# Two expert first layers side by side: a second PSUM bank for the unit's second tile, and a new order of TensorE's, ScalarE's and VectorE's work within a step

**Trace summary.** The page is one execution under the profiler, slowest core; times in us unless marked ns, Lnnn a source line. Parts: engine busy times, 40 slices in busy tenths (PEclk is TensorE's granted clock), DMA queues, the critical chain, the costliest instruction groups (busy, mean ns, idle before and its releaser), DMA issues.

```text
span 1183.2 us, 29397 instructions
## 1 busy us (share of the span) xinstructions
PE 1093.5 (92%) x9344; PEld 952.5 (81%) x9344; DVE 733.2 (62%) x3362; ACT 848.8 (72%) x3086; POOL 584.6 (49%) x562
## 2 busy tenths in 40 slices
PE   3777988898899999999999999999999999999996
PEld 2676877787788888888888888888888888888885
DVE  6554676457666665656666566665666656566662
ACT  2555756666578777787877878787787777878784
POOL 2312215876346666666666654355445544444532
PEclk9798989999999999999999999999999999999998
DMA  9455422331012222222221222322222222222213
GB/s 235 139 170 156 130 64 51 94 79 22 19 33 35 40 27 35 38 40 37 37 31 28 40 42 39 104 37 30 34 39 40 39 35 37 28 34 39 39 17 88
DMA packets 91316, 68.02 MB, mean 57 GB/s; under 512 B 17858, under 2 KB 84837, under 8 KB 91022
## 3 DMA queue, kind: packets, MB, share of 16 engines
q0 software_dynamic: 38208, 23.38, 15.4%
q1 hardware_dynamic: 44638, 38.57, 10.8%
q10 hardware_dynamic: 8320, 4.19, 1.4%
HBM read 39.45 MB, written 35.01 MB: 63 GB/s over the span
## 4 chain that ended last, share of the span: by engine, by line
PE 78%; ACT 6%; issue 6%; DVE 5%; POOL 2%; DMA 2%; SPq 0%; POOLq 0%; ACTq 0%; DVEq 0%
PE p_o L910 14%; PE p_sa L855 8%; PE p_acc L924 8%; PE p_h L756 6%; PE p_v L756 5%; PE p_v L758 4%; PE p_v L757 4%; PE p_sk L860 4%; PE p_h L757 4%; PE p_h L758 4%; ACT probs L658 4%; PE p_sb L855 3%; PE p_qk L983 3%; PE p_qk L756 2%; PE p_qk L757 2%
## 5 line engine op out<-in xcount | busy, mean ns | idle before, releaser
L658 ACT ACTIVATE probs<-masked_s,neg_max 128x256 f32<-128x256 f32 (+1 forms) x1024 | 454.2, 447 | 113.0 <-DVE neg_max L1226 112.8
L560 POOL DMA_INDIRECT sum_dram<-yu,slots x144 | 228.8, 1589 | 278.7 <-DMA sum_dram<-yu,slots 149.3
L1261 DVE TENSOR_TENSOR hgl<-p_h,h 128x256 f32<-128x256 f32 x208 | 88.4, 425 | 313.1 <-ACT h L678 313.0
L910 PE MATMUL p_o<-probs,vs 128*64 128x256 f32 (+1 forms) x2048 | 198.6, 337 | 4.5 <-DVE vs L1244 2.4
L658 ACT ACTIVATION_READ_ACCUMULATOR probs<-masked_s,neg_max 128x1 f32 x1024 | 196.5, 192 | 0.0
L910 PEld LDWEIGHTS p_o<-probs,vs 128*64 128x64 f32 x2048 | 129.9, 139 | 61.1 <-issue 11.4
L860 PE MATMUL p_sk<-qk 64*128 64x128 f32 x1024 | 174.0, 292 | 0.0
L547 POOL DMA_INDIRECT xu<-xn_dram,slots x144 | 143.3, 995 | 55.2 <-issue 42.6
L855 PE MATMUL p_sa<-qk 64*128 64x256 f32 x512 | 148.7, 412 | 15.0 <-issue 14.6
L536 POOL DMA_INDIRECT slots_dram<-pairs,slot_row x128 | 125.9, 983 | 70.2 <-issue 37.7
L682 ACT ACTIVATE th<-gmin 128x256 f32<-128x256 f32 x104 | 43.3, 417 | 155.3 <-DVE gmin L1265 155.3
(11 more groups left out here) (198 smaller groups left out, 2732.5 us busy)
## 6 DMA issues: line engine op xcount, KB each, us to landing
xnT_dram<-xnT SPq DMA_DIRECT2D x32, 256.0 KB, 2.6
xT<-xnT_dram SPq DMA_DIRECT2D x30, 256.0 KB
xg<-in_L_attn_source SPq DMA_DIRECT2D x16, 256.0 KB, 3.0
xs<-in_L_attn_source ACTq DMA_DIRECT2D x8, 512.0 KB, 7.0
xn_dram<-xg SPq DMA_DIRECT2D x16, 256.0 KB, 3.3
sum_dram<-yout POOLq DMA_DIRECT2D x32, 128.0 KB
xu<-xn_dram,slots POOLq DMA_INDIRECT x144
sum_dram<-yu,slots POOLq DMA_INDIRECT x144
```

What stands on the lines that cost most here:

```text
L560: pool.indirect_dma_start(out=sum_dram[:, :], out_offset=bass.IndirectOffsetOnAxis(ap=slots[:, 2 * u.r + i, 0:1].bitcast(U32), axis=0), in ...
L658: ins = act.activation(probs[:, k % 2, x, hh, cols], masked_s[:, x, hh, cols], ACT.Exp, bias=neg_max[:, x, hh, kt:kt + 1], scale=-1.0, acc ...
L910: ins = pe.matmul(p_o[rows, x * L + kt * P:(x + 1) * L], vs[:, k % 2, kt, x * P + DK * hh:x * P + DK * (hh + 1)], probs[:, k % 2, x, hh, Q ...
```

**Timings so far.**

| what | value |
|---|---|
| median of 3 runs | 1184.5 us (1184.18 to 1185.33) |
| the profiled execution's own time | 1184.9 us |
| its span, first to last instruction | 1183.2 us |
| PE busy | 1093.5 us, 92% |
| ACT busy | 848.8 us, 72% |
| DVE busy | 733.2 us, 62% |
| POOL busy | 584.6 us, 49% |
| mean granted TensorE clock | 0.979 |
| the chain that ended last | PE 78%, ACT 6%, issue 6%, DVE 5% |

**Patch.** The unit's two tiles get a bank each: tile 0 stays in p_h, tile 1 goes to p_sa, the bank in which the first scores stand. It may be written once VectorE has masked part 0 (`masked, 4k+1`), and the next step's `scores` wait until VectorE has multiplied tile 1 out of it (`hgl_done, 2n+2`). The wait of tile 1 on tile 0's product goes. PE's list becomes: scores, values, `project_qk(k+1, 1)`, `project_qk(k+1, 0)`, first layer of tile 0, `load_experts` of the next step's unit, first layer of tile 1, gate, `project_v(k)`, the turns, `out_projection(k-2)`, `unit_out`. ScalarE copies p_v and then p_qk, both tiles, and then does parts 2 and 3. VectorE does both products and both clips, then the reciprocal and the scaling, and `split_xu` behind them.

```
+        unit_bank = [p_h, p_sa]
 # ScalarE
-                act.wait_ge(qk_proj, 2 * k + x + 1)
+                act.wait_ge(qk_proj, 2 * k + 2 - x)
-                act.activation(h3[:, i, :], p_h[:, 2 * P:4 * P], ACT.Copy).then_inc(h3_ready, 1)
+                act.activation(h3[:, i, :], unit_bank[i][:, 2 * P:4 * P], ACT.Copy).then_inc(h3_ready, 1)
                 heads_evac(k - 1)
+                qk_evac(k + 1, 1)
+                qk_evac(k + 1, 0)
                 if u.there:
                     copy_h3(u, 0)
-                qk_evac(k + 1, 0)
                 if stats_at(k - 1) == GROUPS // 2 - 1:
                     take_root(1)
                 if u.there:
-                    exps(k, 2)
-                    qk_evac(k + 1, 1)
-                    exps(k, 3)
                     copy_h3(u, 1)
-                else:
-                    qk_evac(k + 1, 1)
-                    exps(k, 2)
-                    exps(k, 3)
+                exps(k, 2)
+                exps(k, 3)
 # TensorE
-                        pe.wait_ge(qk_ready, 2 * k - 1)      # project_qk, x == 0
+                        pe.wait_ge(qk_ready, 2 * k)
+                if duo(k - 1).there:                         # scores
+                    pe.wait_ge(hgl_done, 2 * duo(k - 1).n + 2)
-                    pe.wait_ge(qk_ready, 2 * (k + 1) + 2)    # project_v
+                    pe.wait_ge(qk_ready, 2 * (k + 1) + 1)
-                if u.n or i:                                 # unit_in
-                    pe.wait_ge(hgl_done, 2 * u.n + i)
+                if i == 0 and u.n:
+                    pe.wait_ge(hgl_done, 2 * u.n - 1)
+                if i == 1:
+                    pe.wait_ge(masked, 4 * k + 1)
-                    three(p_h[:, :], stat, w, start=True, stop=True).then_inc(h_done, 1)
+                    three(unit_bank[i][:, :], stat, w, start=True, stop=True).then_inc(h_done, 1)
-                    pe.wait_ge(qk_ready, 2 * (k + 1) + 1)    # unit_out
+                    pe.wait_ge(qk_ready, 2 * (k + 1) + 2)
-                if u.routed:
-                    load_experts(u)
                 scores(k)
                 values(k - 1)
+                project_qk(k + 1, 1)
+                project_qk(k + 1, 0)
                 if u.there:
                     unit_in(u, 0, k)
-                project_qk(k + 1, 0)
-                project_qk(k + 1, 1)
-                out_projection(k - 2)
+                load_experts(duo(k + 1))
                 if u.there:
                     unit_in(u, 1, k)
                 if group_at(k - 1) is not None:
                     gate(group_at(k - 1))
+                project_v(k)
...
                 if k in w2_turns:
                     turn_w2(at(w2_turns, k))
-                project_v(k)
+                out_projection(k - 2)
                 if duo(k - 2).there:
                     unit_out(duo(k - 2), k)
 # VectorE
                     unit_product(u, 0)
                     unit_product(u, 1)
+                    unit_clip(u)
+                    unit_clip_linear(u)
+                invert_denom(k)
+                scale_values(k)
                 if duo(k + 1).routed:
                     split_xu(duo(k + 1))
-                invert_denom(k)
-                scale_values(k)
-                if u.there:
-                    unit_clip(u)
-                    unit_clip_linear(u)
```

More of the change, by code:

```diff
@@ L745, in _ @@
             act.wait_ge(small_in, 16 * SMALL)
+            qk_evac(0, 1)
             qk_evac(0, 0)
-            qk_evac(0, 1)
             for k in range(LAST + 1):
@@ L829, in project_qk @@
                 bank = (p_qk, p_v)[x]
-                if (d, x) == (0, 0):
+                if (d, x) == (0, 1):
                     if b < 2:
@@ L930, in load_experts @@
             def load_experts(u):
+                if not u.routed:
+                    return
                 if u.r % RD == 0:
@@ L933, in load_experts @@
                 for i in range(2):
-                    expert[u.r % 3, i] = pe.value_load(tile_expert[0:1, 2 * u.r + i:2 * u.r + i + 1], min_val=0, max_val=E - 1)
+                    expert[u.r % 4, i] = pe.value_load(tile_expert[0:1, 2 * u.r + i:2 * u.r + i + 1], min_val=0, max_val=E - 1)
             def unit_in(u, i, k):
-                if u.n or i:
-                    pe.wait_ge(hgl_done, 2 * u.n + i)
+                if i == 0 and u.n:
+                    pe.wait_ge(hgl_done, 2 * u.n - 1)
+                if i == 1:
+                    pe.wait_ge(masked, 4 * k + 1)
                 if i == 0 and k <= DS * FIRST_R:
@@ L946, in unit_in @@
                         cols = slice((4 * E + 2 * w + i) * P, (4 * E + 2 * w + i + 1) * P)
-                        ins = three(p_h[:, w * L:(w + 1) * L], [t[:, cols] for t in w13],
+                        ins = three(unit_bank[i][:, w * L:(w + 1) * L], [t[:, cols] for t in w13],
                                     [xT[u.b % 2][:, part, :] for part in range(2)], start=True, stop=True, skip_group_check=True)
@@ L952, in unit_in @@
                     stat = [xuT[part][:, i, :] for part in range(2)]
-                    where = bass.ds(expert[u.r % 3, i] * (4 * P), 4 * P)
+                    where = bass.ds(expert[u.r % 4, i] * (4 * P), 4 * P)
                     w = [w[:, where] for w in w13]
-                    three(p_h[:, :], stat, w, start=True, stop=True).then_inc(h_done, 1)
+                    three(unit_bank[i][:, :], stat, w, start=True, stop=True).then_inc(h_done, 1)
             def unit_turn(u):
@@ L979, in unit_out @@
                 if k + 1 < LAST:
-                    pe.wait_ge(qk_ready, 2 * (k + 1) + 1)
-                where = [bass.ds(expert[u.r % 3, i] * P, P) for i in range(2)]
+                    pe.wait_ge(qk_ready, 2 * (k + 1) + 2)
+                where = [bass.ds(expert[u.r % 4, i] * P, P) for i in range(2)]
                 for i in range(2):
@@ L1024, in _ @@
             pe.wait_ge(qkv_bias_in, 32)
+            project_qk(0, 1)
             project_qk(0, 0)
-            project_qk(0, 1)
             pe.wait_ge(weights_ready, 3)
@@ L1260, in unit_product @@
                 dve.wait_ge(h3_ready, 2 * u.n + i + 1)
-                dve.tensor_tensor(hgl[:, i, :], p_h[:, 0:2 * P], h3[:, i, :], ALU.mult).then_inc(hgl_done, 1)
+                dve.tensor_tensor(hgl[:, i, :], unit_bank[i][:, 0:2 * P], h3[:, i, :], ALU.mult).then_inc(hgl_done, 1)
             def unit_clip(u):
```

**Effect.** The kernel now needs 2.7% less time.

The changed kernel takes 1153.7 us (median of four runs, 1151.6 to 1154.2) against 1184.8 us of the kernel before on the same chip (median of four, 1184.2 to 1185.3): a ratio of 0.973, with a 95% interval of 0.971 to 0.975. The profiled execution took 1154.2 us, its span 1152.3 us, against 1184.9 and 1183.2 us before.

What follows compares the result with a forecast made beforehand. PE was taken to bound the 95 middle steps, with other engines sharing the bound in the first 29. Terms 16.6 + 3.1 + 2.5 = 22.2 us, rounded to 23, took 1184.9 to 1162, so 1161.5 us; range 1153 to 1175.

Steps and rivals of the forecast that it cites:

- rival 3: First 29 steps win more or less: 1153 us with all 10.9 us of waits gone, or 1167 us; chance 0.13.
- The idle time ahead of the scores: The 95 steps: moving the experts' loads hides them, 16.6 us; vanished 0.2 us waits of d = 3 add 3.1 us.
- The cover of the reading: Ahead of tile 1's first layer: PE's 2.7 us of work covers the sequencer's 2.1 us, margin 0.6 us.
- Rival 1: Experts' loads not hidden at the new place: 0.1 to 0.3 us stalls in 72 steps, 1168 to 1182 us; chance 0.14.
- The offsets of a step: When each engine's work comes in the reordered step, counted from its scores, such as tile 0's layer at 4.66.
- The cover of VectorE's split: split_xu behind the scaling ends at 9.35, the next values come at 9.97: covered by 0.6 us.
- rival 2: Other engines' order becomes the bound, delaying values: slower, 1199 us if 1.0 us late, 1228 if 1.3; chance 0.06.
- the extra 0.2 us behind the values: PE's product behind the values is 0.2 us longer; in the new order that falls on the projection.
- Steps that lose out_projection's cover: About eight steps without unit or gate: project_v's wait no longer hidden, 0.41 us longer each, 3 us.
- The eight early units: First 29 steps: 4.5 us from tile 1's waits, 3 us from turn_xn's, 2 us taken off for next steps' waits.
- the rival's other half: Early gain cancelled and the clock at half for a few windows more, +5 us: 1167 us; shared chance 0.13.
- the term of the early steps and the tail: First 29 steps and the last ones: net gain 2.5 us, from -3 to +8.

Runs made afterwards that it cites:

- the double reading: The changed kernel with each pair of experts read twice at the new place, run once: 1200.9 us.

**Why the prediction was right, and where it was wrong.**

It forecast 1161.5 us, faster, in 1153 to 1175; 1153.7 us is faster, 0.7 us inside the low edge of the range and 2.3 us below the forecast's own range of 1156 to 1167. The range held only because it took in rival 3 (1153 us, chance 0.13): the direction and the size in the 95 steps were foreseen, the gain of the early steps was not. Its sum was 22.2 us, and the profiled executions differ by 30.7. Step by step:

- **The idle time ahead of the scores: the size right, the cause too narrow.** For the 95 steps it had 16.6 + 3.1 = 19.7 us; measured were 21.8. Sequence 30 fell by 0.28 us at d = 0 and 0.46 at d = 1 (0.25 and 0.44 in the sum), and by 0.02 and 0.01 at d = 2 and 3. But it credited the 16.6 us to the reading's new place. That place alone wins 8.9 us, and without it, in the new order, nothing is lost.
- **The cover of the reading: right, with terms that were off against each other.** The sequencer was 2.2 us ahead at tile 0's layer (1085.6, PE at 1087.83; forecast about 2) and PE had 0.7 us of that layer: 2.9 us, not 2.7. From that wait it took 0.7 us to the reading (forecast 0.4), 1.3 us to read, and by the double reading 0.2 us to the next product (0.4 had been allowed): 2.2 us, not 2.1. The margin is 0.7 us by these rows and 0.5 by the double reading's longer steps, for 0.6. Rival 1 did not come.
- **The offsets of a step: right to 0.1 us.** From 1083.34, the start of the window (the chain has the first scores at 1083.41; from there PE's are 0.07 us less), PE's chain: values end at 3.04 (forecast 3.04), tile 0's layer starts at 4.65 (4.66), tile 1's at 5.35 (5.36), project_v at 6.05 (6.05), out_projection at 6.97 (6.98), the second layer at 7.86 (7.87). ScalarE and VectorE: copy of p_v 4.64 (forecast 4.61); tile 1's copy 6.08 (6.1), 0.49 us behind tile 0's where a copy of a tile takes 0.26, so held up by 0.23 us (0.3); next part of exponentials 6.36 (6.36); reciprocal 8.03 (8.05); scaling to 8.96 (8.97); split to 9.29 (9.35); next values 9.86 (9.97; 9.92 by the chain). The cover of VectorE's split is 0.57 us where 0.6 was forecast, and rival 2 did not come. What it said of the extra 0.2 us behind the values is seen in the chain: 0.32 us for the first projection where the others take 0.12.
- **Steps that lose out_projection's cover: the price right, the number too high.** Forecast 0.41 us longer, in about eight steps, 3 us. The steps k = 23, 125 and 126 grew by 0.40, 0.42 and 0.42 us, and the wait of the earlier trace rows went from 0.19 to 0.61 us (forecast 0.7). One step paid double: k = 11 grew by 0.85 us, since a wait of 0.81 us is there where none was. Others did not grow (k = 26 by 0.07 us, k = 27 not at all), and some with turns or a gate became shorter: k = 13 by 1.80 us, while k = 14, with a wait of 2.31 us for the copy of p_v, grew by 2.05. All early steps that hold no unit are together 0.3 us longer. With the tail's 0.9 us that is 1.2 us, not 3.
- **The eight early units: the step that failed.** The term was 4.5 us for the four that had waited for tile 1, 3 us for the turn_xn waits, and 2 us taken off because the next step would wait for its own scaling or reading: 5.5 us. The eight steps gained 10.7 us: the four (k = 4, 12, 24, 28) 1.92, 1.88, 1.11 and 0.35 us, 5.3 in all; the other four (k = 0, 8, 16, 20) 1.21, 1.15, 2.04 and 0.99 us, 5.4 in all. No deduction shows in the sum, and the others gained nearly twice their 3 us: at k = 16 for one, the values had waited 0.77 us for the step before, and that wait is gone too. Rival 3 had this case, all 10.9 us of the earlier trace rows gone, at 1153 us; it held the mechanism to be less likely than it was. A part of it is the granted clock, some 7 us less at half speed (worth at most 3.5 us), where the rival's other half had feared more.

The profiled gain of 30.7 us is 8.5 us over the sum of 22.2: 6.9 us lie in the term of the early steps and the tail (2.5 forecast, 10.3 - 0.9 = 9.4 measured) and 2.1 in the 95 steps, less 0.4 us of a later start. Rounding the sum up to 23 took 0.8 us of the miss away. What no step of the prediction considered is how the parts hang together. It summed them; the runs show that they don't add. Each against before on its own chip, the bank alone is 4.1 us slower, out_projection last alone 47.6 us slower, the reading alone 6.0 us faster, and the whole change 28.9 us faster (31.1 in the first comparison).

What stays open: how much of the early gain is the clock's own and how much follows from shorter waits, as no run held one of them fixed; and what the new order of the projections and of their copies is worth by itself.

**What to carry to other kernels.**

When PE has little idle time in a stretch, list its waits per step and ask of each product between them what it covers: here out_projection covered tile 0's multiplication, and could move only when a second bank took that wait away. A free bank on its own moved most of the wait to the next consumer; it paid together with the new order, and by the single run of it 25 of its 31 us hung on ScalarE copying tile 1 ahead of parts 2 and 3. And where two edits each remove the same idle time, run each alone before one is credited.

**What the runs showed of the hardware.**

- Reading two experts' numbers into PE's registers takes the sequencer 1.28 us: 0.30 us for a load, 0.15 us for the register operations and the gaps around them, twice. It costs nothing as long as the queued products last longer; a second pair cost 0.46 to 0.78 us per step. Where PE waited for the sequencer, its product started 0.3 us after the end of the reading (1135.8, 1136.07).
- The 0.2 us by which a product behind the values is longer belongs to the place and not to the product: it went from tile 0's layer (0.43 us against 0.23) to the projection (0.32 us against 0.12).
- PE's busy time can hide a stall: in the 95 steps it fell by 6.9 us with the same products when the stalls went, and the d = 3 step of the run with the reading moved alone shows PE busy for 8.73 of 8.74 us while its weight load waited some 0.25 us (6.0 us in 24) for ScalarE. The step's length tells it (8.44 us before), not the busy share.
